# A routed attention and feed-forward kernel: two normalisations move from GpSimd to VectorE, with new buffers, split weights and a new order of work

## The edit

VectorE normalises the rows of slots 0 and 1; GpSimd keeps slots 2 to 7. Every slot has a row buffer of its own, so no reload waits for a store. The first weights are kept by halves q, and each half is loaded and awaited by itself; the weights of slot 1 are queued ahead of its rows, and those of slot 5 ahead of its. The output bias of units 0 and 1 is copied into PSUM by ScalarE, as that of the later units was already, in place of matmuls with a row of ones; a few matmuls on zeros open the bank first. ScalarE writes that bias with one instruction for both tiles. The buffer of the curve lies in the attention's, and the last unit keeps its hidden values in the buffers of the transposed rows. A comparison for the last slot is done ahead of the end. All engines have a new order of work; the diff shows the parts about the changed functions, and elsewhere the order shifts in the same way by one to three places.

```diff
         wi = sb("wi", [P, KC, E * F])
-        wi_all = sb("wi_all", [P, E, 2, KC, F], F32R)
-        wi_sel = sb("wi_sel", [P, WI_BUFS, 2, KC, F], F32R)
+        wi_all = sb("wi_all", [P, E, 2, 2, KC, GROUP], F32R)
...
         count = sb("count", [1, len(ATT)], I32)
 
-        slot_rows = sb("slot_rows", [P, SLOT_BUFS, TILES, ROW])
+        slot_rows = sb("slot_rows", [P, SLOTS, TILES, ROW])
...
-        reloaded = [sem(f"reloaded{i}") for i in range(SLOT_BUFS)]
-        wi_chosen = [sem(f"wi_chosen{i}") for i in range(WI_BUFS)]
+        reloaded = [sem(f"reloaded{i}") for i in range(SLOTS)]
...
-            return slot_rows[:, s % SLOT_BUFS]
+            return slot_rows[:, s]
...
             return ps_hid[q][:, :].rearrange("p (c n) -> p c n", c=2)[:, :, toks_of(u)]
+
+        def hid_of(u, q, low):
+
+            if u == UNITS - 1:
+                return (x2t_lo if low else x2t_hi)[:, 0, :, q * P:(q + 1) * P]
+            return (hid_lo if low else hid_hi)[:, q]
...
                     sp.wait_ge(scattered[A.a], 16 * A.n)
-                if s >= SLOT_BUFS:
-                    sp.wait_ge(out_done, s - SLOT_BUFS + 1)
-                    sp.wait_ge(stored[(s - SLOT_BUFS) % 2], 32 * ((s - SLOT_BUFS) // 2 + 1))
                 if s == SLOTS - 1:
                     for t in range(TILES):
                         start = sp.snap(start_of[s + t], min_val=0, max_val=TOK - P)
                         sp.dma_start(rows_of(s)[:, t], routed[bass.ds(start, P), :]
-                                     ).then_inc(reloaded[s % SLOT_BUFS], 16)
+                                     ).then_inc(reloaded[s], 16)
                     return
                 start = sp.snap(start_of[s], min_val=0, max_val=TOK - GROUP)
                 sp.dma_start(rows_of(s), routed[bass.ds(start, GROUP), :].rearrange("(t p) d -> p t d", p=P)
-                             ).then_inc(reloaded[s % SLOT_BUFS], 16)
+                             ).then_inc(reloaded[s], 16)
 
             def choose_weights(u):
...
                     sp.wait_ge(hid_done, 2 * (u - WI_BUFS + 1))
-                if u - WI_BUFS >= 2:
-                    sp.wait_ge(y_set, u - WI_BUFS - 1)
-                sp.dma_start(wi_sel[:, u % WI_BUFS:u % WI_BUFS + 1].bitcast(F32),
-                             wi_all[:, bass.ds(expert_of[u], 1)].bitcast(F32)).then_inc(wi_chosen[u % WI_BUFS], 16)
-                sp.dma_start(bias_sel[:, u % WI_BUFS:u % WI_BUFS + 1], act_bias[:, bass.ds(expert_of[u], 1)]
-                             ).then_inc(bias_chosen[u % WI_BUFS], 16)
+                    sp.wait_ge(y_set, u - WI_BUFS + 1)
+                b = u % WI_BUFS
+                for q in range(2):
+                    sp.dma_start(wi_sel[:, b:b + 1, q].bitcast(F32), wi_all[:, bass.ds(expert_of[u], 1), q].bitcast(F32)
+                                 ).then_inc(wi_chosen[b][q], 16)
+                    if q == 0:
+                        sp.dma_start(bias_sel[:, b:b + 1], act_bias[:, bass.ds(expert_of[u], 1)]
+                                     ).then_inc(bias_chosen[b], 16)
 
...
             choose(1)
+            choose_weights(1)
             reload(1)
             choose(2)
             reload(2)
-            choose_weights(1)
             choose_weights(2)
             choose(3)
...
             choose(5)
+            choose_weights(5)
             reload(5)
-            choose_weights(5)
             choose(6)
...
                                         rows[:, t], None).then_inc(scattered[A.a], 16)
 
             def second_norm(s):
-                pool.wait_ge(reloaded[s % SLOT_BUFS], 16 * (s // SLOT_BUFS + (2 if s == SLOTS - 1 else 1)))
-                if s >= 2:
-                    pool.wait_ge(x2_turned, s - 1)
-                else:
-                    pool.wait_ge(wi_lo_done, E)
+                pool.wait_ge(reloaded[s], 32 if s == SLOTS - 1 else 16)
+                pool.wait_ge(x2_turned, s - 1)
+                if s == 2:
+                    pool.wait_ge(x2n_done, 2 * TILES)
...
             second_scale(ATT[2])
-            first_scale(ATT[4])
             scatter(4)
             scatter(5)
-            second_norm(0)
             scatter(6)
             scatter(7)
+            first_scale(ATT[4])
             second_scale(ATT[3])
             scatter(8)
-            second_norm(1)
             scatter(9)
             scatter(10)
             scatter(11)
...
             scatter(12)
-            second_norm(4)
             scatter(13)
             scatter(14)
             scatter(15)
+            second_norm(4)
             send(0, 0)
             send(0, 1)
+            second_norm(5)
             send(1, 0)
-            second_norm(5)
+            second_norm(6)
             send(1, 1)
-            second_norm(6)
             send(2, 0)
-            second_norm(7)
             send(2, 1)
             send(3, 0)
+            second_norm(7)
             send(3, 1)
...
                     act.wait_ge(bias_chosen[u % WI_BUFS], 16 * (u // WI_BUFS + 1))
+                if n == 0:
+                    act.wait_ge(xc_turned, NT // 2)
                 if u >= 1:
                     act.wait_ge(hid_done, n - 1)
...
                 act.wait_ge(hid_done, n + 1)
-                if u:
+                if 0 < u < UNITS - 1:
                     act.wait_ge(second_done, n - 1)
-                act.copy(hid_hi[:, q, :, toks_of(u)], hid_ps(u, q)).then_inc(hid_hi_done, 1)
+                act.copy(hid_of(u, q, 0), hid_ps(u, q)).then_inc(hid_hi_done, 1)
 
             def wi_hi(e):
...
                 act.wait_ge(bias_chosen[u % WI_BUFS], 16 * (u // WI_BUFS + 1))
-                act.wait_ge(out_done, u - 1)
-                for t in tiles_of(u):
-                    last = act.copy(y_of(u, t), bias_sel[:, u % WI_BUFS, 2 * EC:])
-                last.then_inc(y_set, 1)
+                if u == 0:
+                    act.wait_ge(y_open, 1)
+                if u == 1:
+                    act.wait_ge(gate_done, NT)
+                if u >= 2:
+                    act.wait_ge(out_done, u - 1)
+                n = len(tiles_of(u))
+                act.copy(ps_y[u % 2][:, half(tiles_of(u)[0]).start:].rearrange("p (t d) -> p t d", t=n),
+                         bias_sel[:, u % WI_BUFS, 2 * EC:].unsqueeze(1).broadcast_to((P, n, D))).then_inc(y_set, 1)
 
...
-            centre(15)
+            biases()
             add_up(ATT[2])
+            wo_hi(0)
+            keep_xc_t(7)
             wo_hi(1)
-            keep_xc_t(7)
-            wo_hi(0)
+            keep_x2t(0)
             add_square(8)
             add_square(9)
-            keep_x2t(0)
+            add_square(10)
+            add_square(11)
             exps(12)
             exps(13)
             exps(14)
-            add_square(10)
             exps(15)
-            add_square(11)
             bend(0, 0)
+            keep_probs_t(ATT[4])
+            add_up(ATT[3])
+            set_y(0)
+            keep_hi(0, 0)
             bend(0, 1)
-            keep_probs_t(ATT[4])
...
             keep_hi(0, 1)
+            bend(1, 0)
             add_square(12)
-            bend(1, 0)
+            keep_x2t(2)
             add_square(13)
+            keep_hi(1, 0)
             add_square(14)
-            keep_hi(1, 0)
...
-                dve.tensor_tensor(wi_all[:, e, 1], wi[:, :, e * F:(e + 1) * F], wi_all[:, e, 0].bitcast(F32), ALU.subtract
+                dve.tensor_tensor(wi_all[:, e, :, 1], wi_of(e), wi_all[:, e, :, 0].bitcast(F32), ALU.subtract
                                   ).then_inc(wi_lo_done, 1)
...
+                dve.wait_ge(reloaded[s], 32 if s == SLOTS - 1 else 16)
+                dve.wait_ge(wi_lo_done, E)
+                for t in range(TILES):
+                    dve.tensor_scalar(x2n[:, s % 2, t], rows_of(s)[:, t, 0:D], rows_of(s)[:, t, NM2:NM2 + 1],
+                                       rows_of(s)[:, t, RS2:RS2 + 1], ALU.add, ALU.mult).then_inc(x2n_done, 1)
 
             def x2t_low(s):
...
             def hidden_low(u, q):
                 n = 2 * u + q
                 dve.wait_ge(hid_hi_done, n + 1)
-                if u:
+                if 0 < u < UNITS - 1:
                     dve.wait_ge(second_done, n - 1)
-                dve.tensor_tensor(hid_lo[:, q, :, toks_of(u)], hid_ps(u, q),
-                                  hid_hi[:, q, :, toks_of(u)].bitcast(F32), ALU.subtract).then_inc(hid_lo_done, 1)
+                dve.tensor_tensor(hid_of(u, q, 1), hid_ps(u, q), hid_of(u, q, 0).bitcast(F32), ALU.subtract
+                                  ).then_inc(hid_lo_done, 1)
 
             def add_base(u):
...
 
-            def take_first():
+            def compare_sides():
                 s = SLOTS - 1
+                dve.wait_ge(reloaded[s], 32)
                 dve.tensor_scalar(side[:, :], rows_of(s)[:, :, GATE], 0.0, None, ALU.is_lt).then_inc(side_done, 1)
                 dve.wait_ge(side_done, 1)
                 dve.tensor_tensor(chosen[:, 0:1], side[:, 0:1], side[:, 1:2], ALU.is_equal)
```

(189 more changed lines are left out.)

37 lines of the change are left out of this document (17 added, 20 removed).

## What the kernel has to compute

```python
x = x + xattn(layernorm(x), ctx, mask)      # softmax(q ctx^T / 16) ctx, masked
h = layernorm(x)
top = argmax(softmax(h @ Wg.T))             # expert 0 or 1, per token
out0 = gelu(h @ W0a.T + b0a) @ W0b.T + b0b  # 256 -> 512 -> 256
out1 = relu(h @ W1a.T + b1a) @ W1b.T + b1b
x = x + where(top == 0, out0, out1)
```

## Baseline

| quantity | before |
|---|---|
| median of three runs | 115.08 us |
| profiled execution, device time | 111.44 us |
| profiled execution, span of the core | 109.7 us |
| TensorE matmuls busy | 90.2 us (82%) |
| VectorE busy | 72.2 us (66%) |
| ScalarE busy | 67.4 us (61%) |
| GpSimd busy | 57.8 us (53%) |
| chain that ended last: TensorE | 44% of the span |
| chain that ended last: DMA | 15% of the span |
| chain that ended last: ScalarE | 12% of the span |
| mean granted TensorE clock | 0.981 of full speed |

### One profiled run, no edit

One profiled execution on the slowest core, in us unless ns is written; L12 is line 12 of the kernel. 1 busy time (PEld: TensorE's weight loads), 2 busy tenths in 40 slices (PEclk: granted clock), 3 DMA queues, 4 the chain that ended last, 5 costly groups with the idle time before them and its releaser, 6 DMA issues.

```text
span 109.7 us, 2767 instructions
## 1 busy us (share of the span) xinstructions
PE 90.2 (82%) x904; PEld 79.7 (73%) x904; DVE 72.2 (66%) x224; ACT 67.4 (61%) x187; POOL 57.8 (53%) x79
## 2 busy tenths in 40 slices
PE   3998996976687696999987999559999999999700
PEld 4985562665457583799886999549998999899600
DVE  4458689999827798597945692057794745774710
ACT  3547999979969799239646644166675546464100
POOL 4941406888988348880407777462577024571060
PEclk9999999999999999999999999999999999999975
DMA  2899999996098239999159522994599962121011
GB/s 74 277 333 375 402 386 422 370 380 225 32 327 300 102 99 307 420 399 396 74 120 370 190 100 96 309 328 135 138 385 419 381 266 100 45 96 52 0 48 48
DMA packets 11297, 25.58 MB, mean 233 GB/s; under 512 B 1554, under 2 KB 6802, under 8 KB 9876
## 3 DMA queue, kind: packets, MB, share of 16 engines
q1 hardware_dynamic: 9698, 21.18, 53.5%
q0 software_dynamic: 1536, 4.23, 10.5%
q10 hardware_dynamic: 50, 0.00, 0.0%
HBM read 10.53 MB, written 4.23 MB: 135 GB/s over the span
## 4 chain that ended last, share of the span: by engine, by line
PE 44%; DMA 15%; ACT 12%; issue 10%; SPq 10%; POOL 3%; DVE 2%; POOLq 1%; ACTq 0%
DMA x_sb<-x 10%; PE ps_hid L1136 6%; PE ps_y L1172 6%; PE ps_hid L1138 6%; PE ps_hid L1142 6%; PE ps_y L1180 5%; PE ps_y L1174 5%; DMA wi_sel<-wi_all 5%; ACT square L550 4%; PE ps_turn L1115 4%; SPq L291 3%; SPq L297 3%; ACT probs L537 3%; SPq L294 2%; PE ps_read L1095 2%
## 5 line engine op out<-in xcount | busy, mean ns | idle before, releaser
L446 POOL DMA_INDIRECT out<-wo,slot_rows x16 | 15.5, 971 | 16.2 <-DVE wo L852 7.3
L834 DVE SCALAR_TENSOR_TENSOR ps_hid<-ps_hid,bias_sel,curve 128x256 f32<-128x256 f32 (+1 forms) x36 | 15.3, 472 | 11.5 <-ACT curve L577 11.2
L1136 PE MATMUL ps_hid<-x2t_hi,wi_sel 128*128 128x256 f32 (+1 forms) x72 | 18.5, 290 | 2.7 <-issue 2.6
L1172 PE MATMUL ps_y<-wo_all,hid_hi 128*128 x68 | 17.7, 292 | 1.2 <-issue 1.2
L430 POOL DMA_INDIRECT routed<-rows,place x16 | 16.2, 1014 | 4.2 <-issue 3.3
L586 ACT CAST hid_hi<-ps_hid 128x512 fp32r<-128x512 f32 (+1 forms) x18 | 10.1, 564 | 13.1 <-DVE ps_hid L834 9.5
L1138 PE MATMUL ps_hid<-x2t_hi,wi_sel 128*128 128x256 f32 (+1 forms) x72 | 17.7, 280 | 0.0
L577 ACT ACTIVATE curve<-ps_hid,bias_sel 128x256 f32<-128x256 f32 (+1 forms) x36 | 14.6, 462 | 5.0 <-PE ps_hid L1142 5.0
L1174 PE MATMUL ps_y<-wo_all,hid_hi 128*128 x68 | 17.0, 282 | 0.0
L845 DVE TENSOR_TENSOR hid_lo<-ps_hid,hid_hi 128x512 fp32r<-128x512 f32 (+1 forms) x18 | 11.8, 658 | 6.8 <-ACT hid_hi L586 6.0
L1136 PEld LDWEIGHTS ps_hid<-x2t_hi,wi_sel 128*128 128x128 f32 x72 | 13.6, 188 | 3.5 <-issue 3.2
(11 more groups left out here) (89 smaller groups left out, 164.1 us busy)
## 6 DMA issues: line engine op xcount, KB each, us to landing
wi_sel<-wi_all SPq DMA_DIRECT2D x9, 1024.0 KB
x_sb<-x SPq DMA_DIRECT2D x8, 256.0 KB, 5.6
ctx_t_sb<-ctx_t SPq DMA_DIRECT2D x8, 256.0 KB, 5.1
ctx_sb<-ctx SPq DMA_DIRECT2D x8, 256.0 KB, 6.6
slot_rows<-routed SPq DMA_DIRECT2D x7, 260.0 KB, 2.7
bias_sel<-act_bias SPq DMA_DIRECT2D x9, 132.0 KB
wi<-w_in SPq DMA_DIRECT2D x1, 1024.0 KB, 7.2
wo<-w_out SPq DMA_DIRECT2D x1, 1024.0 KB
```

The lines of the kernel that those rows point to most:

```text
L446: pool.indirect_dma_start(out, bass.IndirectOffsetOnAxis(ap=ids, axis=0), out_sb[:, s % 2, t], None).then_inc(stored[s % 2], 16)
L834: last = dve.scalar_tensor_tensor(out=hid_ps(u, q)[:, c], in0=hid_ps(u, q)[:, c], scalar=bias_sel[:, u % WI_BUFS, k:k + 1], in1=curve[:, q ...
L1136: pe.matmul(dst(c), weight(0, k, c), hi, start=(c == 0 and k == 0), stop=False, skip_group_check=True)
L1172: pe.matmul(y_of(u, t), hid_hi[:, q, c, toks], weight(0, c), start=False, stop=False, skip_group_check=True)
```

## Expected

Loads and the attention chain lead until about 36 us, then TensorE sets the end; 1.7 + 0.8 + 1.2 + 0.3 - 0.7 = 3.3 us, plus tail tenths, takes 115.1 to 111.4 us, between 108.0 and 115.0.

## On the chip

Run time went up by 2.2%.

The kernel became slower. It took 114.89 us in the median of ten runs (112.98 to 116.48), beside 113.11 us (110.61 to 118.35, ten runs) for the kernel before in the same comparison, 1.6% more. The ratio is 1.0215 [1.0134, 1.0296], so that it is slower is clear, and whether by over 2% is not. Ratios given with an interval leave out executions that took over 1.5% longer than the fastest of their kernel, which leaves two of the 19 runs of before in the comparison with the first four variants, so medians of all runs stand beside them, and where an interval belongs to medians the text says so.

What follows compares the result with a forecast made beforehand.

Steps and rivals of the forecast that it cites:

- a gain of 0.8 us: TensorE, output bias of slots 0 and 1: dropping two rounds of fp32 matmuls, 1.05 us in the chain for the first.
- The 1.7 us from an earlier scatter of the fourth block: GpSimd: without slot 1's normalisation, fourth attention block scattered 1.5 to 2 us earlier, slot 3 following; 1.7 us gained.
- the two holes in the products of slots 3 and 4: TensorE: holes of 1.17 and 1.28 us, about half closed by the new order of ScalarE and VectorE; 1.2 us gained.
- The 0.3 us for a reload that waits for no store: Load queue before slot 6's rows: no wait for an output store, so weights behind come sooner; 0.3 us gained.
- the 0.7 us charged to VectorE: VectorE takes over two slots at about its own busiest time; a cost of 0.7 us.
- The counter-story: Slot 1's weights delay its rows and scatters some 3 us, VectorE waits, about 115.5 us; no chance of its own given.

Runs made afterwards that it cites:

- the first four variants: After, with bank opened early, high parts first, slot 0's bias by matmuls, or slot 3's sum moved back: 0.9997, 1.0162, 0.9991, 1.029 of before.

## Afterwards

### Why the prediction was wrong

The prediction was a gain of 3.3 us, to 111.4 us, and the kernel became slower by some 2%.

**The main cause.** The change has ScalarE copy the output bias of slot 0 into PSUM, where matmuls on zeros first open the bank (start its sums), in place of matmuls with a row of ones. So the second product of slot 0 waits for a copy by ScalarE, and that copy for a signal from TensorE; the signal came 2.59 us late, because TensorE's signals to other engines were held back while GpSimd issued indirect scatters back to back. The matmuls that open the bank ended at 45.84 us by the record, the copy was released at 48.43 us, and the second product began at 50.09 us in place of 46.60 us. With the bank opened one step earlier, and nothing else changed in what is computed, the kernel took 0.9997 [0.9857, 1.0138] of the time before (medians 111.64 and 113.46 us), where the change as made took 1.0215 [1.0134, 1.0296]. With the bias of that slot by matmuls again it took 0.9991 [0.9857, 1.0125] (median 111.93 us). With a pause of GpSimd between its second and third scatter the signal came 0.01 us behind the record, at 45.41 us.

**The step that failed.** The prediction booked the bias only as work taken from TensorE, a gain of 0.8 us. It did not follow who writes the bias now, what that engine waits for, and which of TensorE's products waits for it. A chain from TensorE to ScalarE and back to TensorE was put where none had been. By the busy times it would have looked cheap (0.59 us of copy and a signal); the delay of the signal could not have been priced from them. It could have been seen, though: the trace of before has a late signal of the same kind, told below.

**What it cost.** The second product began 3.5 us later. Soon after, behind a window with 1.28 of 5 us busy, TensorE's clock fell to 1.2 GHz: in the chain that ended last 12 matmuls took 0.21 us in place of 0.12, and four low parts 0.85 us in place of 0.47, together 12 x 0.09 + 0.38 = 1.5 us. ScalarE was stuck in the same wait, so the squares of the fifth block came late, and its variance on GpSimd ran at 58.60 us in place of 52.70. These 5.0 us are more than the loss measured, as the gains of the change are set against them; nor did opening the bank early give all of them back, for TensorE then stood 1.66 us at the next late signal.

**The 1.7 us from an earlier scatter of the fourth block.** The prediction had the block scattered 1.5 to 2 us earlier and slot 3 to follow. The last scatter was issued until 47.60 us in place of 48.30, only 0.7 us earlier, but the block's rows had landed at 49.63 us in place of 54.43. Slot 3 did not follow: it was normalised at 59.94 us, 2.35 us later than before. The prediction took the scatter for what slot 3 waits for; in the new order the load queue stood until 52.56 us, ahead of the weights and the rows of slot 3, for VectorE's merge of the second half of slot 0, and that merge stood behind the hole. With the bank opened early alone the merge was behind the late turn of slot 1, and slot 3 ran at 57.77 us, no earlier than before (57.59). With a pause between the scatters as well it ran at 54.95 us, although the last scatter was issued until 48.16 us, hardly earlier than before. There is an irony in it: it is the removal of the normalisation of slot 1 from between the scatters that left them without a pause. In the kernel before, the turn of slot 1 ended at 45.62 us, behind that normalisation, and its signal arrived at 46.05.

**The 1.2 us from the two holes in the products of slots 3 and 4.** The cause given, the order of ScalarE and VectorE, does not fit the trace of before. At the first hole both operands of the product behind it were done at 66.97 us (ScalarE) and 67.69 us (VectorE), and TensorE stood from 69.56 to 70.73 us with nothing in the trace to wait for. In the same stretch GpSimd issued six indirect transfers in a row until 69.44 us, and the signals of three products, recorded as done at 66.71, 68.14 and 69.56 us, all arrived between 70.81 and 71.06 us. The second hole, from 72.76 to 74.04 us, ends with a low part that VectorE finished at 73.94 us. Followed back without a gap of over 0.05 us, the chain is that low part, a high part on ScalarE, a merge on VectorE and a curve on ScalarE that started at 70.84 us, on the signal that arrived at 70.81 us, 4.10 us late. That the holes belong to the held signals is read from these times and was not tested. In the kernel after no pause of TensorE between 59 and 82 us is over 0.41 us; with the bank opened early, under the same order of ScalarE and VectorE, pauses of 1.86 and 1.04 us stand there again. So the order alone does not close them.

VectorE's timeline of before at the end of the second hole:

```profile
73.25 0.69 DVE L845 TENSOR_TENSOR hid_lo<-ps_hid,hid_hi 128x512 fp32r<-128x512 f32 x1 [0.65 <-ACT hid_hi L586]
```

**The other terms.** The 0.3 us for a reload that waits for no store and the 0.7 us charged to VectorE were not tested by themselves. The counter-story, that the weights of slot 1 hold back its rows, named nearly the right time (115.5 us) by a wrong mechanism: VectorE normalised slot 1 at 43.83 us without any wait for its rows.

**The rivals.** The order of ScalarE's work alone does not make the hole: with the high parts made first, the product still began only at 49.14 us. What that order is worth in time stays open (1.0162 [0.9735, 1.059], median 113.66 us beside 113.46). Nor does a later hole, of 2.00 us ahead of 84 us, behind VectorE's sum of slot 3, make the loss: with that sum moved back TensorE was busy without a hole from 79 to 84 us, the hole at the bias stood unchanged (4.86 us), and the kernel took 1.029 [1.0104, 1.0476].

**The sum.** 3.3 us of 115.1 is a gain of 2.9%. With the bank opened early and a pause between the scatters the kernel took 109.94 us beside 112.88 in the medians of all runs, a ratio of 0.974 [0.959, 0.991]; with the bank opened early alone the medians give 0.984. So a gain of the size forecast is within reach once no signal is late there. But the interval is wide, the pause is no part of the change, and the one term that could be followed, that of slot 3, came by another way than the one given: that the total fits is in part luck.

### What to carry to other kernels

When work moves from one engine to another, write down the new chain of waits as well as the moved busy time: an operation that costs 0.6 us on an idle engine can stop the bottleneck for 3.8 us if it sits between two of its products. Follow the load queue in the same way: a merge moved back by a few places held the weights and rows of a later slot for 7.5 us. Before GpSimd's work between indirect transfers is moved away, look at which signals of TensorE fall into the stretch, and give them an earlier place or leave a pause there. A wait put down to "remote", to an unknown queue or to a releaser long done is worth comparing with GpSimd's issues.

### What the runs showed of the hardware that was not expected

While GpSimd issues indirect transfers back to back (0.96 to 1.57 us each, 0.30 us apart), signals from TensorE to other engines can arrive 2.2 to 2.6 us after the recorded end of the matmul, and together: in the kernel after the opened bank at 48.43 and the turn of slot 1 at 48.49 us, though 0.44 us lie between their records. Outside such runs the same signals arrive about 0.01 us after the record, and with a pause of GpSimd in the run they did so too (45.40 to 45.41 us). Counted over the traces of before and after: of 61 signals of TensorE whose matmul's record ended during an indirect issue or within 0.30 us behind one, 27 arrived over 0.1 us late, and of the 97 others 3 did. Of the 531 signals of ScalarE and VectorE in the same two traces none did, so it is TensorE's signals that are held. Not each of them is held until the run of issues ends: in before one recorded at 65.30 us arrived at 66.31 us, within the fourth of the six issues. A single issue did not always hold them: in before two signals recorded at 72.32 and 72.76 us, within one issue from 72.09 to 73.11, arrived 0.01 us later.

The kernel before had this already. GpSimd's timeline of before:

```profile
67.21 0.96 POOL L446 DMA_INDIRECT out<-wo,slot_rows  x1 [0.30 <-issue]
68.48 0.96 POOL L446 DMA_INDIRECT out<-wo,slot_rows  x1 [0.30 <-issue]
```

ScalarE's timeline of before:

```profile
70.84 0.84 ACT L577 ACTIVATE curve<-ps_hid,bias_sel 128x256 f32<-128x256 f32 x2 [3.28 <-PE ps_hid L1142]
```

The product of line 1142 that this curve waits for is recorded as done at 66.71 us; its signal arrived at 70.81, 4.10 us later and 1.37 us after the last of six issues in a row. ScalarE idled for 3.28 us, on a kernel whose busy times show nothing of it.

The Trainium skill, page "Perfetto Trace Analysis", section "Tensor Engine Instruction (MATMUL, LD_WEIGHTS)", says that the recorded end of a matmul is worked out from its size, and that the signal goes out later, when PSUM has acknowledged the data: "the TE profile time is a model, not a measurement". The traces agree that the two differ, 45.84 beside 48.43 us. What inside the chip holds the signal while GpSimd issues was not found, nor whether it is the signal or the acknowledgement ahead of it that is late; the runs show only that it goes with the issuing, and that a pause lets it through.
